# States of a recurrence stored by chunk and step, and other slots in the front of the graph convolutions behind it

### What does this kernel compute?

```python
def step(carry, xs):                      # the recurrence, over 3125 rows of layernorm(x)
    h, c = carry
    xi_t, xf_t, xg_t, xo_t = xs
    i_t = sigmoid(xi_t + h @ V_i)
    f_t = sigmoid(xf_t + h @ V_f)         # not used by what follows
    g_t = tanh(xg_t + h @ V_c)
    o_t = sigmoid(xo_t + h @ V_o)
    c_new = h * c + i_t * g_t
    h_new = o_t * tanh(c_new)
    return ((h_new, c_new), h_new)

def gcn_layer(h, src, dst, norm, n, W, b):
    h = h @ W
    msg = h[src] * norm[:, None]
    return segment_sum(msg, dst, num_segments=n) + b
...
x = x + recurrence(layernorm(x))
x = x + gcn_layer(relu(gcn_layer(relu(gcn_layer(layernorm(x), W1, b1)), W2, b2)), W3, b3)
x = x + mixture(layernorm(x))
x = x + gcn(layernorm(x), W)              # one layer, without loops and bias
...
```

### What does the change do?

HS is laid out as two halves of 125 chunks of 25 steps instead of 25 steps of two halves of 125 chunks: the 125 states of a step lie 25 elements (100 bytes) apart, and the 125 rows that TensorE turns at once lie together. The ordering copies on ScalarE, their buffers and their semaphore are gone. In the front the pairs are normalised one to two slots later, the statistics are joined in four groups instead of five, the product goes through three PSUM banks instead of two, and the order of the parts in a slot is another one on each engine. In the first layer's sums the turn and the spread of the features' maximum, and the bound that follows from them, are moved one tile on. The core of the diff:

```diff
@@ class Sweeps @@
     def old_h(self, n):
         w, s = n // L, n % L
-        return self.HS[:, s - 1, :, :] if s > 0 and n != self.first else self.H[w % 2][:, :, 0:NC]
+        return self.HS[:, :, :, s - 1] if s > 0 and n != self.first else self.H[w % 2][:, :, 0:NC]
 
     def new_h(self, n):
         w, s = n // L, n % L
-        return self.HS[:, s, :, :] if s < L - 1 else self.H[(w + 1) % 2][:, :, 1:NC + 1]
+        return self.HS[:, :, :, s] if s < L - 1 else self.H[(w + 1) % 2][:, :, 1:NC + 1]
...
-                e.tensor_copy(HS[:, L - 1, :, :], self.new_h(first + steps - 1))
+                e.tensor_copy(HS[:, :, :, L - 1], self.new_h(first + steps - 1))
@@ class Convolution @@
     RING = 8
-    JOINT = [range(0, 2), range(2, 5), range(5, 8), range(8, 11), range(11, 13)]
-    SLOT = [2, 3] + [i + 3 for i in range(2, 13)]
+    JOINT = [range(0, 2), range(2, 6), range(6, 10), range(10, 13)]
+    SLOT = [3, 4] + [i + 5 for i in range(2, 13)]
...
     def size(self, n):
-        return self.k.PS[:, 6 + n % 2, 0:D]
+        return self.k.PS[:, 7, 0:D]
...
     def tensor_order(self, e, i):
-        e.wait_ge(*self.ordered.at(i + 1))
         if i >= 2:
             e.wait_ge(*self.added.at(i - 1))
         for n, t in enumerate(PAIRS[i]):
             for x in range(2):
                 m = e.transpose(k.PS[0:P, i % 2, n * D + 128 * x:n * D + 128 * x + 128],
-                                self.rows[i % 3][:, n, x, :, :].rearrange("p c s -> p (c s)"), k.ident[:, :])
+                                self.HS[:, x, 5 * t:5 * t + 5, :].rearrange("p c s -> p (c s)"), k.ident[:, :])
         m.then_inc(*self.order_full.by())
...
     def tensor_multiply_pair(self, e, i):
-        if i >= 2:
-            e.wait_ge(*self.rest0.at(i - 1))
+        if i >= 3:
+            e.wait_ge(*self.rest0.at(i - 2))
         for n, t in enumerate(PAIRS[i]):
             for h in range(2):
-                m = e.matmul(self.k.PS[0:P, 4 + i % 2, n * D:n * D + D], self.XT[:, t % 4, h, :], self.w[0][:, h, :],
+                m = e.matmul(self.k.PS[0:P, 4 + i % 3, n * D:n * D + D], self.XT[:, t % 4, h, :], self.w[0][:, h, :],
                              start=h == 0, stop=h == 1)
...
     def tensor(self, e):
+        if self.HS is not None:
+            self.tensor_order(e, 0)
         for i in range(self.SLOT[-1] + 2):
-            if self.HS is not None and i < 13:
-                self.tensor_order(e, i)
+            if i in self.SLOT:
+                self.tensor_turn_pair(e, self.SLOT.index(i))
+            if self.HS is not None and i + 1 < 13:
+                self.tensor_order(e, i + 1)
             if i == 1:
                 self.tensor_size(e, 0)
-            if i in self.SLOT:
-                self.tensor_turn_pair(e, self.SLOT.index(i))
             if i - 1 in self.SLOT:
                 self.tensor_multiply_pair(e, self.SLOT.index(i - 1))
...
                 if t == 0 and n == 0:
                     self.tensor_sums(e, v, range(0, T))
-                    for x in range(1, self.layers):
-                        self.tensor_size(e, x)
+                    if more:
+                        self.tensor_size(e, 1)
...
-                    if t == 2:
+                    if t == (3 if n == 0 else 2):
                         self.tensor_sums(e, v, range(0, 4))
                         self.tensor_top_spread(e, n)
                         self.tensor_sums(e, v, range(4, 13))
                     else:
                         self.tensor_sums(e, v, range(0, 13))
                     if t == 1 and n == 0:
+                        self.tensor_size(e, 2)
+                    if t == 2 and n == 0:
                         self.tensor_top_turn(e, n)
...
-    def scalar_order(self, e, i):
-
-        if i >= 3:
-            e.wait_ge(*self.order_full.at(i - 2))
-        for n, t in enumerate(PAIRS[i]):
-            for x in range(2):
-                m = e.activation(self.rows[i % 3][:, n, x, :, :].rearrange("p c s -> p s c"),
-                                 self.HS[:, :, x, 5 * t:5 * t + 5], ACT.Copy)
-        m.then_inc(*self.ordered.by())
...
     def scalar(self, e):
-        ends = [g[-1] for g in self.JOINT]
-        if self.HS is not None:
-            self.scalar_order(e, 0)
+        ends = [g[-1] + 1 for g in self.JOINT]
         for i in range(self.SLOT[-1] + 2):
-            if self.HS is not None and i + 1 < 13:
-                self.scalar_order(e, i + 1)
+            if i in self.SLOT:
+                self.scalar_turned_pair(e, self.SLOT.index(i))
             if i == 0:
                 self.scalar_size(e, 0)
-            if i in self.SLOT:
-                self.scalar_turned_pair(e, self.SLOT.index(i))
             if i in ends:
                 self.scalar_root(e, ends.index(i))
             if i - 1 in self.SLOT:
...
     def vector_front(self, e):
-        firsts, ends = [self.SLOT[g[0]] for g in self.JOINT], [g[-1] for g in self.JOINT]
-        for i in range(self.SLOT[-1] + 3):
-            if self.HS is not None and i < 13:
-                self.vector_add(e, i)
+        firsts, ends = [self.SLOT[g[0]] for g in self.JOINT], [g[-1] + 1 for g in self.JOINT]
+        for i in range(self.SLOT[-1] + 4):
             if i in firsts:
                 self.vector_root(e, firsts.index(i))
             if i in self.SLOT:
                 self.vector_normalise(e, self.SLOT.index(i))
+            if self.HS is not None and i < 13:
+                self.vector_add(e, i)
+            if i in ends:
+                self.vector_join(e, ends.index(i))
+            if i - 3 in self.SLOT:
+                self.vector_rows_pair(e, self.SLOT.index(i - 3))
             if i < 13:
                 self.vector_stats(e, i)
-            if i - 2 in self.SLOT:
-                self.vector_rows_pair(e, self.SLOT.index(i - 2))
-            if i in ends:
-                self.vector_join(e, ends.index(i))
-            if i == 1:
+            if i == 2:
                 self.vector_size(e, 0)
                 self.vector_first_scale(e)
...
-                if more and t == 1:
+                if more and t == (2 if n == 0 else 1):
                     self.vector_bound(e, n + 1)
-                if more and t > 0:
+                if more and t == 2 and n == 0:
+                    self.vector_rows(e, T)
+                if more and t > (1 if n == 0 else 0):
                     self.vector_rows(e, (n + 1) * T + t - 1)
@@ recurrence_and_convolutions @@
-        HS = room[:, 0:2 * N].rearrange("p (s x c) -> p s x c", s=L, x=2)
+        HS = room[:, 0:2 * N].rearrange("p (x c s) -> p x c s", s=L, x=2)
```

More of the change, by code:

```diff
@@ L2139, in recurrence_out @@
     with ExitStack() as ctx:
-        rows = [k.sb(ctx, [128, 2, 2, 5, L]) for _ in range(3)]
-        ordered, full, added = k.sig("ordered"), k.sig("order_full"), k.sig("order_added")
+        full, added = k.sig("order_full"), k.sig("order_added")
         with k.block() as block:
-            @block.scalar
-            def _(e):
-                for i, ts in enumerate(PAIRS):
-                    if i >= 3:
-                        e.wait_ge(*full.at(i - 2))
-                    for n, t in enumerate(ts):
-                        for x in range(2):
-                            m = e.activation(rows[i % 3][:, n, x, :, :].rearrange("p c s -> p s c"),
-                                             HS[:, :, x, 5 * t:5 * t + 5], ACT.Copy)
-                    m.then_inc(*ordered.by())
             @block.tensor
@@ L2156, in _ @@
                 for i, ts in enumerate(PAIRS):
-                    e.wait_ge(*ordered.at(i + 1))
                     if i >= 8:
@@ L2162, in _ @@
                             m = e.transpose(k.PS[0:P, i % 8, n * D + 128 * x:n * D + 128 * x + 128],
-                                            rows[i % 3][:, n, x, :, :].rearrange("p c s -> p (c s)"), k.ident[:, :])
+                                            HS[:, x, 5 * t:5 * t + 5, :].rearrange("p c s -> p (c s)"), k.ident[:, :])
                     m.then_inc(*full.by())
@@ L2194, in __init__ @@
             self.lo.append(halves[:, 1, :, :])
-        if HS is not None:
-            self.rows = [k.sb(ctx, [128, 2, 2, 5, L]) for _ in range(3)]
         self.ads = [k.sb(ctx, [P, N], f16) for _ in range(self.RING)]
@@ L2209, in __init__ @@
         self.both, self.apart = k.sb(ctx, [P, T, 2]), k.sb(ctx, [P, T])
-        (self.ordered, self.order_full, self.added, self.stats, self.joined, self.rooted, self.ready, self.normed,
+        (self.order_full, self.added, self.stats, self.joined, self.rooted, self.ready, self.normed,
          self.turned0, self.xt0_out, self.multiplied0, self.hi0_out, self.rest0) = (
-            k.sig(x) for x in ("pair_ordered", "pair_order_full", "pair_added", "pair_stats", "stats_joined",
+            k.sig(x) for x in ("pair_order_full", "pair_added", "pair_stats", "stats_joined",
                                "spread_rooted", "root_ready", "pair_normed", "pair_turned", "pair_xt_out",
@@ L2247, in size @@
```

(10 more changed lines are left out.)

### What does the profiler show before the change?

How to read it: one execution, slowest core, us unless ns; L and a number is a source line. 1 busy time by engine, 2 the same in 40 slices (tenths; PEclk the granted TensorE clock), 3 DMA queues, 4 the chain that set the end, 5 groups by cost and what they waited for, 6 DMA issues and landing times. The chain is left out here.

```text
span 4332.9 us, 66636 instructions
## 1 busy us (share of the span) xinstructions
PE 3488.8 (81%) x23646; PEld 3059.5 (71%) x23646; DVE 2687.4 (62%) x6869; ACT 1614.3 (37%) x4212; POOL 1295.1 (30%) x1348
## 2 busy tenths in 40 slices
PE   4677774845777785898898999799997799959695
PEld 3566654643565665785788888689997799949695
DVE  6899996564888857874788888732124433353544
ACT  2344543212444444562666666521101233320131
POOL 6777761736777720000000000000000222200263
PEclk8777787977788787999999999999999899979898
DMA  5555553344555555410000000224444311153425
GB/s 157 134 155 151 145 141 109 94 107 121 143 152 152 144 158 139 105 48 15 1 1 1 1 1 1 68 76 123 118 137 162 99 37 38 34 137 109 146 72 127
DMA packets 196538, 418.07 MB, mean 96 GB/s; under 512 B 54821, under 2 KB 127659, under 8 KB 195840
## 3 DMA queue, kind: packets, MB, share of 16 engines
q1 hardware_dynamic: 135296, 250.07, 20.6%
q0 software_dynamic: 60928, 164.04, 13.7%
HBM read 329.61 MB, written 84.35 MB: 96 GB/s over the span
## 5 line engine op out<-in xcount | busy, mean ns | idle before, releaser
L820 POOL DMA_INDIRECT sb<-features,sb x850 | 838.6, 987 | 262.1 <-issue 258.1
L1964 PE MATMUL ps<-sb 128*128 128x125 f32 x5184 | 635.6, 279 | 71.1 <-DVE sb L2028 70.1
L1964 PEld LDWEIGHTS ps<-sb 128*128 128x128 f32 x5184 | 595.0, 192 | 111.8 <-DVE sb L2028 110.5
L2339 PE MATMUL ps<-sb 125*125 125x256 f16 x5000 | 565.0, 273 | 0.0
L2339 PEld LDWEIGHTS ps<-sb 125*125 125x125 f16 x5000 | 551.7, 137 | 5.7
L3263 ACT ACTIVATE sb<-ps,sb 128x128 f32<-128x128 f32 x784 | 221.0, 376 | 550.7 <-PE ps L3189 549.3
L1995 ACT ACTIVATE sb<-ps 128x125 f32<-128x125 f32 x1296 | 330.7, 273 | 223.2 <-PE ps L1964 194.6
L1117 PE MATMUL ps<-sb 128*125 128x260 f32 x1700 | 386.0, 386 | 9.4 <-PEq L1115 8.7
L3189 PE MATMUL ps<-sb 128*128 128x128 f32 x3136 | 384.8, 278 | 1.8 <-DVE sb L3230 1.8
L1117 PEld LDWEIGHTS ps<-sb 128*125 128x125 f32 x1700 | 317.9, 189 | 93.0 <-issue 41.4
L3189 PEld LDWEIGHTS ps<-sb 128*128 128x128 f32 x3136 | 370.8, 195 | 2.5 <-DVE sb L3230 2.3
(11 more groups left out here) (352 smaller groups left out, 5015.5 us busy)
## 6 DMA issues: line engine op xcount, KB each, us to landing
sb<-adj SPq DMA_DIRECT2D x125, 683.6 KB
neg<-sb SPq DMA_DIRECT2D x25, 683.6 KB
adj<-sb SPq DMA_DIRECT2D x25, 683.6 KB
sb<-neg SPq DMA_DIRECT2D x25, 683.6 KB
sb<-rows_y SPq DMA_DIRECT2D x30, 560.0 KB
sb<-in_L_ffn_W SPq DMA_DIRECT2D x16, 1024.0 KB
sb<-features,sb POOLq DMA_INDIRECT x850
sb<-adj SPq DMA_DIRECT2D x125, 79.3 KB
```

Of the source, the lines that this page charges most:

```text
L820: e.indirect_dma_start(hgs[i % 4][:, w, :], None, k.HR, indirect(ids[i % 3][:, w:w + 1])).then_inc(*hg_in[i % 4].by(16))
L1964: return e.matmul(sums(n, g)[:, 0, :], V[:, y, (4, 0, 5, 1, 2, 3)[g], :], self.old_h(n)[:, y, :], start=False, stop=y == 1, skip_group_che ...
L2339: m = e.matmul(self.k.PS[0:P, v % 2, 0:D], self.ads[v % self.RING][:, j * P:j * P + P], part[:, j, :], start=j == 0 and x == 0, stop=j == ...
```

### How long did it take before?

| | |
|---|---|
| median of 3 runs | 4330.64 us (4326.41 to 4331.25) |
| the profiled execution, its time and span | 4334.49 us, 4332.9 us |
| TensorE busy, share of the span | 3488.8 us, 81% |
| VectorE busy | 2687.4 us, 62% |
| ScalarE busy | 1614.3 us, 37% |
| recurrence's steps, 2072.0 to 2777.5 us: TensorE, VectorE, ScalarE busy | 635.3, 579.8, 479.0 of 705.5 us |
| front of the first convolution, 2783.0 to 2846.5 us | 41.7, 38.2, 32.0 of 63.5 us |
| mean granted TensorE clock in these two stretches | 1.00, 0.85 |

### Faster or slower?

New time over old: 1.1097, so slower.

The changed kernel takes 4806.44 us (median of 8, 4799.22 to 4811.51) beside 4330.94 us of the kernel before (median of 8): ratio 1.1097, 95% interval 1.1085 to 1.1109. It is slower by 475 us, and the predicted 4316 us and the range up to 4390 us are missed.

What follows compares the result with a forecast made beforehand. It took TensorE to bound the recurrence, and waits for VectorE's rows and ScalarE's ordering copies to lengthen the first front's slots. Front -12 us and the removed 2.07 us wait summed to -14 us: 4316 us, range 4303 to 4390.

Steps and rivals of the forecast that it cites:

- the term for reading the states 100 bytes apart: Recurrence, 207 of 216 steps: TensorE's moving operand is read 100 bytes apart; no cost in the sum, no row showing it.
- The strongest rival: Recurrence: a column read 100 bytes apart takes twice as long, adding 596 us, about 4,910 us; chance three in ten.
- VectorE's part: Recurrence: VectorE writes and reads states 100 bytes apart; writes looked free from ScalarE's copies, no cost in the sum.
- The front: First convolution's front: slots, early start and lighter slots together -12 us, all on the path.
- the early start without the first copies: First convolution's front: starting early without the first ordering copies gives 4 us.
- The slots: First convolution's front: slots of about 3.2 us instead of 4.24; ten full slots give back about 10 us.
- The lighter slots at the end: First convolution's front: two more, lighter slots cost about 2 us.
- The wait at the turn of the maximum: First layer's sums: moving the turn behind another tile of sums should remove TensorE's 2.07 us wait.
- The last front: Last convolution's front: change put at zero.
- The sum of the gains, 14 us: Whole kernel: front -12 us, the 2.07 us wait removed, last front zero; sum -14 us.

### Why was the prediction wrong?

The main cause of the measured outcome is TensorE's reading of a moving operand whose columns lie 100 bytes apart. With that alone put into the kernel before, as a constant tile in place of the states, it took 4808.08 us instead of 4332.43 us; with that alone taken out of the changed kernel, it took 4335.92 us instead of 4806.44 us.

- **The step that failed: the term for reading the states 100 bytes apart, put at nothing.** The forecast added up the gains of the front and of the sums, and held no cost for the recurrence. The evidence for that was ScalarE's ordering copies, which write 100 bytes apart and take 1.17 us for four. That is evidence of ScalarE and of nothing else. For TensorE's reads no row stood in the trace, and the gap was filled with a chance of three in ten instead of with what the stage could bear: a recurrence in which TensorE is busy for 635 of 705 us has nowhere to hide a slower pass. Measured, a pass went from 0.12 to 0.23 us and the recurrence grew by about 490 us.
- **The strongest rival was named, and its size came out near.** The prediction named as the way to the other side that a column read 100 bytes apart takes twice as long, 596 us in all. TensorE's busy time grew by 555 us, as a pass became a little less than twice as long; and the step of before also held a wait of about 0.3 us for the new state, which the longer passes cover, so that TensorE's idle time went from 71 to 7.5 us. The difference of the two is the 491 us.
- **VectorE's part was missed too, but is small.** Its write of 125 states went from 286 to 389 ns and its product with the old states from 409 to 594 ns. With TensorE reading side by side and only VectorE working 100 bytes apart, the 216 steps took 21 us longer (705 to 726 us), which by itself more than eats the gain of the slots.
- **The front: right in its sum, not in its terms.** Forecast were 12 us less, and 11.2 us came. Of these terms, the early start without the first copies was to give 4 us and gave 0.15 us: with no copy to wait for, TensorE still started 6.07 us after the recurrence's last reduction, and the trace names nothing that it waited for. The slots were to give 10 us and gave 15.2 us: from the first turn of states to the last it took 33.5 us (3278.1 to 3311.6) instead of 48.7 us (2786.6 to 2835.3), and nine successive groups of turns stand 3.0 us apart on average (3287.45 to 3311.50 us, eight slots; forecast 3.2). The lighter slots at the end were to cost 2 us and cost 4.2 us: from the last turn of states to the first sums it took 15.6 us instead of 11.4 us. That the sum fits is luck in part. With the other slots alone, and ScalarE's ordering copies kept two slots ahead, 9.5 of the 11.2 us were there already, so that the missing copies were worth 1.7 us.
- **The wait at the turn of the maximum: gone, but not for the forecast reason alone.** The forecast was TensorE's wait of 2.07 us. That matmul waits for nothing now, the next turn waits 0.76 us, so that 1.3 us of waiting went. Another 1.7 us came from the clock: behind the wait of before it had fallen to the 1.2 GHz level for 3.4 us (0.72 on average over 6 us), and the next 24 matmuls took 4.45 us; now it stays at 2.4 GHz (1.00) and they take 2.78 us. The stretch from the first sums to the last front is 3.2 us shorter.
- **The last front: a little better than the zero forecast.** From the matmul of the weights' sizes to the first sums it went from 42.3 us (3839.71 to 3881.98) to 40.5 us (4317.02 to 4357.54).
- **The sum of the gains, 14 us: right in size.** The kernel with the other slots, but with the states stored as before and the ordering copies kept, took 4317.19 us beside 4332.43 us, 15.2 us less.

ScalarE's ordering copies were misread, too. Four in a row start 0.21 to 0.26 us apart, so that their sum looks free, but a single copy's record lasts 465 ns (the median). ScalarE's tanh from SBUF to SBUF, side by side, takes 305 ns for as many elements. Both rows are of the kernel before, the first with shortest/median/longest, the second with busy time and mean:

```profile
L2395 ACT ACTIVATE sb<-sb x50: 429/465/481, 2783.0 to 2831.5; 128x125 f32<-128x125 f32 x50
L2000 ACT ACTIVATE sb<-sb 128x125 f32<-128x125 f32 x432 | 131.5, 305 | 3.2 <-DVE sb L2024 0.3
```

The copies also read in runs of five columns, so these rows don't show that it is the write that lasts longer. They do show that the copies were no evidence for a free distance.

What sets most of TensorE's cost is not the distance as such: with the constant tile's columns 8 bytes apart the kernel took 4332.31 us, as before, with 16 bytes 4786.38 us and with 100 bytes 4808.08 us. The Trainium skill, SBUF — State Buffer, section "Door 1: The DMA port swizzle", says that SBUF is read in lines of 16 bytes and that two accesses to a line are needed to hide its latency. The runs agree: with two columns in 16 bytes a pass takes 0.12 us, as side by side, and with one it takes 0.225 to 0.23 us. The same section of the Trainium skill calls a stride of four fp32 elements free. For TensorE's moving operand 16 bytes, which is four elements, cost 467 us (4786.38 beside 4319.49 us of the kernel before, each run once), and the measurement decides. The runs don't show whether it is the line's latency or its bandwidth that limits the pass, nor what distances between 8 and 16 bytes do.

### What carries over to other kernels?

Before a layout is changed to spare a reordering copy, count who reads the data how often: here ScalarE's ordering copies for 13 pairs of row tiles, worth 1.7 us of the path in the new slots, were traded for 207 steps of strided reads in a stage that is bound by TensorE, at some 2.35 us each. For an fp32 matmul like this one, keep the moving operand so that at least two columns lie in 16 bytes. What a stride costs one engine says nothing of another engine, and the time of several instructions in a row can hide that each of them lasts longer. So take the price from a run in which that engine does that access: a constant tile with the stride in question, put in place of the operand, gives it in one run.

### What did the runs show of the hardware that was not expected?

- TensorE's fp32 matmul with 125 moving columns goes at 0.12 us a pass with columns 4 or 8 bytes apart, and at 0.225 to 0.23 us at 16 or 100 bytes, at a granted clock of 1.00 (2.4 GHz) in all of these runs.
- VectorE's fp32 tensor_tensor with a write 100 bytes apart took 389 instead of 286 ns for 125 elements, and with one operand read so 594 to 623 instead of 409 ns for 250 elements. ScalarE's copies of 125 elements that write so, and read in runs of five, lasted 465 ns each but started 0.21 to 0.26 us apart; its tanh with both sides unbroken lasted 305 ns.
- A wait of 2.07 us on TensorE in the first layer's sums was followed by 3.4 us at the 1.2 GHz level, in which a matmul of the sums started every 0.213 instead of 0.109 us; behind a wait of 0.76 us at the same place of the changed kernel the clock stayed at 2.4 GHz.
